# NF4 decode in a fused transformer kernel: two bounds at a time by rounding to eight-bit whole numbers, and new engine orders

## The edit

The bounds are taken in pairs. A line through two neighbouring bounds is rounded to an eight-bit whole number by the write of the result, so it is -1, 0 or 1 (or further out). A second pass makes of it a line with the first step at 0 and both steps at 1, and a clip at 0 and at the sum of both completes it. On ScalarE the two passes are Identity with an int8 output and Relu, for five pairs; the upper clip is done by VectorE in the instruction that accumulates. VectorE also compares with the one bound that stands alone. GpSimd makes two pairs in six passes and one add. The orders of all five engines are rewritten (not shown; for example, SyncE's now begins "i1 k1 l1 o1 q1" where it was "i12 k2 q2"), and two buffers share memory with others (`ones` with `wg`, `rot_a` and `rot_b` with `cutc` and `cutc2`).

```diff
-def sign_shift(bound):
+def stair(low, high, rising, fused):
     f = np.float32
-    b = f(bound)
-    above = np.nextafter(b, f(2))
-    for i in range(1, 4096):
-        s = f(1 + i / 1024)
-        low, high = f(s * b), f(s * above)
-        shift = np.nextafter(low, f(9))
-        if low < shift < high and float(s) * float(b) < float(shift) < float(s) * float(above):
-            return float(s), float(shift)
-    raise ValueError(bound)
+    up = lambda b: np.nextafter(f(b), f(2))
+    points = [(low, -1), (up(low), 0), (high, 0), (up(high), 1)] if rising else [(low, 1), (up(low), 0), (high, 0), (up(high), -1)]
+    slope = 1.0 / (float(f(high)) - float(f(low))) * (1 if rising else -1)
+    ulps = np.arange(-400, 401)
+    scale = (f(slope) + ulps * np.spacing(f(slope))).astype(np.float32)[:, None]
+    middle = -0.5 * (float(f(low)) + float(f(high))) * slope
+    shift = (f(middle) + ulps * np.spacing(f(middle))).astype(np.float32)[None]
+    right = np.ones((ulps.size, ulps.size), bool)
+    for value, whole in points:
+        if fused:
+            made = (f(value).astype(np.float64) * scale.astype(np.float64) + shift.astype(np.float64)).astype(np.float32)
+        else:
+            made = (f(value) * scale).astype(np.float32) + shift
+        right &= np.rint(made) == whole
+    found = np.argwhere(right)
+    assert len(found), (low, high)
+    a, b = found[np.abs(found - ulps.size // 2).sum(1).argmin()]
+    return float(scale[a, 0]), float(shift[0, b])
...
-POOLED = (1, 5, 9, 13)
-SIGNED = tuple(k for k in range(N_LEVELS) if k not in POOLED)
-N_SIGNS = len(SIGNED) - 1
-STEEP = 2.0 ** 60
-UNIT = 0.5 * NF4_RISES[SIGNED[0]]
-def half_rise(k):
-    return 0.5 * NF4_RISES[k] / UNIT
-LEAST = NF4_CODE[0] / UNIT + sum(half_rise(k) for k in SIGNED)
+ALONE = 0
+UNIT = NF4_RISES[ALONE]
+class Pair:
+    def __init__(self, bound, fused):
+        self.above = bound > 6
+        inner, outer = (bound, bound + 1) if self.above else (bound, bound - 1)
+        low, high = min(inner, outer), max(inner, outer)
+        self.scale, self.shift = stair(NF4_BOUNDS[low], NF4_BOUNDS[high], self.above, fused)
+        self.first, self.second = NF4_RISES[inner] / UNIT, NF4_RISES[outer] / UNIT
+        self.top = self.first + self.second
+OUTERMOST = Pair(13, True)
+PARTS = [Pair(11, True), Pair(6, True), Pair(4, True), Pair(2, True)]
+POOLED = [Pair(7, False), Pair(9, False)]
+N_PARTS = len(PARTS)
+N_STEPS = N_PARTS + 1
+PART_RING = 4
...
-        sign, pooled = sb("sign", [P, SIGN_RING, WIDEST], BF16), sb("pooled", [P, 2, WIDEST])
-        slope = sb("slope", [P, 2, WIDEST])
-        shift = sb("shift", [P, N_LEVELS])
+        whole, whole_out, whole_pool = sb("whole", [P, 2, WIDEST], I8), sb("whole_out", [P, WIDEST], I8), sb("whole_pool", [P, 2, WIDEST], I8)
+        part, pooled, second = sb("part", [P, PART_RING, WIDEST]), sb("pooled", [P, 2, WIDEST]), sb("second", [P, WIDEST])
         absmax, inv = sb("absmax", [P, 2, WIDEST // BLOCK]), sb("inv", [P, 2, WIDEST // BLOCK])
-        shifts = [sign_shift(b) for b in NF4_BOUNDS]
...
+        rot_a, rot_b = (t[:].rearrange("p a b -> p (a b)")[:, 0:D].rearrange("p (h t) -> p h t", h=GROUP) for t in (cutc, cutc2))
...
             def rises():
-                levels = len(POOLED)
-                names = ["slope 0", "slope 1", "clip 0", "clip 1"]
-                for j in range(2, levels):
-                    names += [f"slope {j}", f"add {j - 1}", f"clip {j}"]
-                names.append(f"add {levels - 1}")
-                steps = len(names) - 1
                 yield
                 for n in range(len(CODE_TILES)):
-                    v_n, sum_n = tile_v(n), pooled_part(n)
-                    def made(name):
-                        return steps * n + names.index(name) + 1
-                    def slope_of(j):
-                        factor, at = shifts[POOLED[j]]
+                    _, a, b = CODE_TILES[n]
+                    lines = [pooled_part(n), second[:, 0:b - a]]
+                    wholes = [whole_pool[:, t, 0:b - a] for t in (0, 1)]
+                    def made(i):
+                        return 6 * n + i
+                    for t, pair in enumerate(POOLED):
                         yield
-                        if j == 0:
+                        if t == 0:
                             pool.wait_ge(s_scaled, n + 1)
-                            if n:
-                                pool.wait_ge(s_pooled, n)
-                        elif j == 2:
-                            pool.wait_ge(s_pool_step, made("clip 0"))
-                        elif j > 2:
-                            pool.wait_ge(s_pool_step, made(f"add {j - 2}"))
-                        pool.tensor_scalar(tile_slope(n, j % 2), v_n, factor * STEEP, -at * STEEP, ALU.mult, ALU.add).then_inc(s_pool_step, 1)
-                    def clip(j):
-                        rise, low = NF4_RISES[POOLED[j]] / UNIT, 0.0 if j else LEAST
+                        pool.tensor_scalar(wholes[t], tile_v(n), pair.scale, pair.shift, ALU.mult, ALU.add).then_inc(s_pool_step, 1)
+                    for t, pair in enumerate(POOLED):
                         yield
-                        if j == 0 and n >= 2:
+                        if t == 0 and n >= 2:
                             pool.wait_ge(s_added_pool, n - 1)
-                        pool.wait_ge(s_pool_step, made(f"slope {j}"))
-                        t = tile_slope(n, j % 2)
-                        pool.tensor_scalar(t if j else sum_n, t, low + rise, low, ALU.min, ALU.max).then_inc(s_pool_step, 1)
-                    def add(j):
+                        if t == 1 and n:
+                            pool.wait_ge(s_pooled, n)
+                        pool.wait_ge(s_pool_step, made(1 + t))
+                        pool.tensor_scalar(lines[t], wholes[t], pair.second, pair.first, ALU.mult, ALU.add).then_inc(s_pool_step, 1)
+                    for t, pair in enumerate(POOLED):
                         yield
-                        pool.wait_ge(s_pool_step, made(f"clip {j}"))
-                        pool.tensor_tensor(sum_n, sum_n, tile_slope(n, j % 2), ALU.add).then_inc(s_pooled if j == levels - 1 else s_pool_step, 1)
-                    yield from slope_of(0)
-                    yield from slope_of(1)
-                    yield from clip(0)
-                    yield from clip(1)
-                    for j in range(2, levels):
-                        yield from slope_of(j)
-                        yield from add(j - 1)
-                        yield from clip(j)
-                    yield from add(levels - 1)
+                        pool.wait_ge(s_pool_step, made(3 + t))
+                        pool.tensor_scalar(lines[t], lines[t], pair.top, 0.0, ALU.min, ALU.max).then_inc(s_pool_step, 1)
+                    yield
+                    pool.wait_ge(s_pool_step, made(6))
+                    pool.tensor_tensor(lines[0], lines[0], lines[1], ALU.add).then_inc(s_pooled, 1)
...
-            def signs():
+            def parts():
                 yield
                 load_tile(0)
                 yield
                 act.wait_ge(in_dft, 16)
                 for n in range(1, V_RING):
                     load_tile(n)
-                act.wait_ge(s_shift, 1)
                 for n in range(len(CODE_TILES)):
-                    for k in range(N_SIGNS):
-                        yield
-                        if k == 0:
-                            act.wait_ge(s_scaled, n + 1)
-                        before = N_SIGNS * n + k - SIGN_RING
-                        if before >= 0:
-                            m, j = divmod(before, N_SIGNS)
-                            act.wait_ge(s_step, steps_made(m, j))
-                        act.activation(tile_sign(n, k), tile_v(n), ACT.Sign, bias=shift[:, SIGNED[k + 1]:SIGNED[k + 1] + 1], scale=shifts[SIGNED[k + 1]][0]).then_inc(s_sign, 1)
+                    for k in range(N_PARTS + 1):
+                        if k < N_PARTS:
+                            yield
+                            if k == 0:
+                                act.wait_ge(s_scaled, n + 1)
+                            if N_PARTS * n + k >= 2:
+                                act.wait_ge(s_part, N_PARTS * n + k - 1)
+                            act.activation(tile_whole(n, k), tile_v(n), ACT.Identity, bias=PARTS[k].shift, scale=PARTS[k].scale).then_inc(s_whole, 1)
+                        if k:
+                            yield
+                            before = N_PARTS * n + k - 1 - PART_RING
+                            if before >= 0:
+                                act.wait_ge(s_step, steps_made(*divmod(before, N_PARTS)))
+                            act.wait_ge(s_whole, N_PARTS * n + k)
+                            act.activation(tile_part(n, k - 1), tile_whole(n, k - 1), ACT.Relu, bias=PARTS[k - 1].first, scale=PARTS[k - 1].second).then_inc(s_part, 1)
                     if n + V_RING < len(CODE_TILES):
```

(87 more changed lines are left out.)

## The program it belongs to

```python
def nf4_quant_dequant(w):
    flat = w.reshape(-1, BLOCKSIZE)          # 64
    absmax = jnp.max(jnp.abs(flat), axis=1, keepdims=True)
    normalized = flat / jnp.where(absmax == 0, 1.0, absmax)
    bounds = (NF4_CODE[:-1] + NF4_CODE[1:]) * 0.5
    idx = jnp.searchsorted(bounds, normalized)
    return (NF4_CODE[idx] * absmax).reshape(shape)
dq1 = nf4_quant_dequant(w1)
dq2 = nf4_quant_dequant(w2)
dq3 = nf4_quant_dequant(w3)
gate = jnp.einsum('bsd,hd->bsh', x, dq1)
up = jnp.einsum('bsd,hd->bsh', x, dq2)
h = jax.nn.silu(gate) * up
return jnp.einsum('bsh,dh->bsd', h, dq3)
```

## The kernel as it stood

| | |
|---|---|
| time, median of 3 runs | 406.92 us (404.4 to 408.53) |
| span of the profiled execution, slowest core | 408.3 us |
| spans of the 8 cores | 398.9 to 408.3 us |
| TensorE busy, weight load busy | 327.5 us, 246.1 us |
| VectorE busy | 352.2 us |
| ScalarE busy | 297.9 us |
| GpSimd busy | 317.4 us |
| bytes moved by DMA | 57.82 MB, 142 GB/s on the mean |

### Its profile

One profiled execution on the slowest core, in us unless ns is written; L12 is line 12 of the kernel. 1 busy time (PEld: TensorE's weight loads), 2 busy tenths in 40 slices (PEclk: granted clock), 3 DMA queues, 4 the chain that ended last, 5 costly groups with the idle time before them and its releaser, 6 DMA issues. The chain is left out here.

```text
span 408.3 us, 5426 instructions; the slowest of 8 cores (398.9 to 408.3 us)
## 1 busy us (share of the span) xinstructions
PE 327.5 (80%) x1710; PEld 246.1 (60%) x1718; DVE 352.2 (86%) x471; ACT 297.9 (73%) x532; POOL 317.4 (78%) x251
## 2 busy tenths in 40 slices
PE   0848688788999988976568958778978898849997
PEld 0446468776678753544257658766646643339987
DVE  2499899998869999998798997999999998899973
ACT  0833759999999989775148376968997689957760
POOL 1976899897979999989725976689999769866960
PEclk9999999898888888877657868989999888857887
DMA  7994435879997328421140313672945424000000
GB/s 180 287 313 118 140 80 198 268 191 268 310 333 225 111 75 254 120 74 51 51 154 2 103 54 110 216 241 80 283 160 185 154 103 138 3 0 0 2 2 26
DMA packets 16796, 57.82 MB, mean 142 GB/s; under 512 B 4992, under 2 KB 6528, under 8 KB 12416
## 3 DMA queue, kind: packets, MB, share of 16 engines
q1 hardware_dynamic: 14320, 48.89, 38.8%
q10 hardware_dynamic: 2448, 8.59, 6.7%
HBM read 57.21 MB, written 0.26 MB: 141 GB/s over the span
## 5 line engine op out<-in xcount | busy, mean ns | idle before, releaser
L1228 DVE SCALAR_TENSOR_TENSOR ps<-sign,ps 128x1024 f32<-128x1024 bf16 (+1 forms) x170 | 201.8, 1187 | 14.9 <-ACT ps L958 3.1
L941 ACT ACTIVATE sign<-v,shift 128x1024 bf16<-128x1024 f32 (+1 forms) x170 | 183.4, 1128 | 8.6 <-DVE ps L1228 6.1
L559 POOL TENSOR_TENSOR pooled<-pooled,slope 128x1024 f32<-128x1024 f32 (+1 forms) x51 | 116.0, 2275 | 3.1
L545 POOL TENSOR_SCALAR slope<-v 128x1024 f32<-128x1024 f32 (+1 forms) x68 | 69.1, 1016 | 6.6 <-POOL pooled L559 2.2
L576 PE MATMUL ps<-xnT,q_ring 128*128 128x128 f32 x512 | 68.9, 300 | 0.2 <-ACT xnT L831 0.2
L576 PE MATMUL ps<-o_ring,oT 128*128 128x512 f32 x128 | 67.9, 681 | 0.9 <-ACT oT L882 0.8
L576 PEld LDWEIGHTS ps<-xnT,q_ring 128*128 128x128 f32 x512 | 67.4, 216 | 0.7 <-ACT xnT L831 0.7
L516 POOL TENSOR_TENSOR v<-v,inv 128x1024 f32<-128x1024 f32 (+1 forms) x17 | 31.4, 1848 | 34.7 <-DVE inv L1213 34.7
L554 POOL TENSOR_SCALAR slope<-slope 128x1024 f32<-128x1024 f32 (+1 forms) x51 | 51.4, 1009 | 3.0
L576 PEld LDWEIGHTS ps<-o_ring,oT 128*128 128x128 f32 x128 | 26.3, 216 | 30.1 <-issue 27.9
L958 ACT ACTIVATE ps<-v,shift 128x1024 f32<-128x1024 f32 (+1 forms) x17 | 18.7, 1098 | 14.2 <-DVE u L1239 9.1
(11 more groups left out here) (178 smaller groups left out, 485.8 us busy)
## 6 DMA issues: line engine op xcount, KB each, us to landing
q_ring<-in_q SPq DMA_DIRECT2D x16, 1024.0 KB, 8.7
o_ring<-in_o SPq DMA_DIRECT2D x16, 1024.0 KB, 8.0
kv_ring<-in_kv SPq DMA_DIRECT2D x16, 512.0 KB, 4.6
v<-in_gates ACTq DMA_DIRECT2D x11, 512.0 KB, 6.8
v<-in_downs ACTq DMA_DIRECT2D x4, 512.0 KB, 3.5
region<-in_w SPq DMA_DIRECT2D x1, 1024.0 KB, 12.0
region<-in_wb SPq DMA_DIRECT2D x1, 1024.0 KB, 7.7
v<-in_downs ACTq DMA_DIRECT2D x2, 352.0 KB, 3.3
```

The lines of the kernel that those rows point to most:

```text
L545: pool.tensor_scalar(tile_slope(n, j % 2), v_n, factor * STEEP, -at * STEEP, ALU.mult, ALU.add).then_inc(s_pool_step, 1)
L559: pool.tensor_tensor(sum_n, sum_n, tile_slope(n, j % 2), ALU.add).then_inc(s_pooled if j == levels - 1 else s_pool_step, 1)
L941: act.activation(tile_sign(n, k), tile_v(n), ACT.Sign, bias=shift[:, SIGNED[k + 1]:SIGNED[k + 1] + 1], scale=shifts[SIGNED[k + 1]][0]).the ...
L1228: dve.scalar_tensor_tensor(tile_sum(n), tile_sign(n, k), half_rise(SIGNED[k + 1]), tile_sum(n), ALU.mult, ALU.add).then_inc(s_step, 1)
```

## Expected

The prediction took VectorE to set the decode's pace, with TensorE's 80% busy time limiting the gain. From 407 us it took off 8 for the last stretch and 10 for TensorE's earlier idle time: 389 us, range 374 to 403.

## Measured

The kernel now needs 2.1% more time.

The changed kernel takes 415.49 us (median of five runs, 414.82 to 418.85) where the kernel before takes 406.92 us. The ratio is 1.0212, with a 95% interval of 1.0157 to 1.0267: it is slower, by about 2%. The forecast was 389 us.

What follows compares the result with a forecast made beforehand.

Steps and rivals of the forecast that it cites:

- way to the other side: ScalarE becomes the decode's bottleneck, its paired dependent passes preceding copies TensorE awaits: 422 us; chance of slower 0.10.
- 85 fewer accumulations of VectorE: In the decode, five of ten accumulations go in each of 17 tiles, at 1187 ns each: 101 us.
- GpSimd's adds: In the decode, one add a tile in place of three, 34 fewer at 2275 ns: 77 us less.
- not 19: In the decode, ScalarE makes ten passes a tile instead of eleven, 17 fewer at 1128 ns: 19 us less.
- eight-bit operands cost no more than float ones: In the decode, eight-bit outputs and inputs were taken to cost what the float passes cost.
- the last accumulations: In the last stretch, half of VectorE's decode accumulations in the chain that ended last go: 8 us.
- half of the 20.8 us from 160 to 240 us: TensorE's idle time behind the decode there, shared with other waits; half taken as won, 10 us.

## Afterwards

### Why the prediction was wrong

The prediction said 389 us, faster, and the kernel took 415.49 us, 2.1% slower than the 406.92 us before.

**The main cause: the rewritten engine orders, not the decode.** With the new decode whole, its steps put in the places of the old ones and all else in the orders of before, the kernel took 374.4 us, 8.4% less than before (ratio 0.9158, 0.9063 to 0.9252); with the rewritten orders it took 415.5 us. The orders cost 41 us and the decode brings 32 us. The sum of the prediction, 407 - 8 - 10 = 389, had no term for the orders, though the change rewrote all five: they stood only in its way to the other side, as what might put ScalarE's passes ahead of copies, with a chance of 0.10 for slower. That is the step that failed. Without the new orders the forecast would have been 15 us too high.

**Where the orders lose.** The two kernels can be cut at the same events: the first norm, the second residual sum, the sums behind the first large attention and ahead of and behind the last attention, and the end. Between these, 28 us go at the start, 8 in the middle (between the two attentions) and 17 in the last attention, and 10 come back in the first large attention, mostly by TensorE's clock, which was 0.97 there against 0.79. At the start SyncE issues 4.5 MB of weights ahead of the inputs, and VectorE has the conversion of a mask, which was not used before 107.9 us in the kernel before, in front of the first norm: the norm begins at 35.96 us, not at 7.13. A start made late in this way with nothing else changed took the old kernel to 439.6 us, 31 us more than the 408.9 that it took unchanged on the same chip, so there it reaches the end in full. In the last attention TensorE stands idle 23.9 us in place of 10.0; its largest wait there, 10.5 us in place of 4.0, is for the rotated queries, an add on GpSimd, and two adds that stand behind a whole decode tile make 6.4 us of it. The rest of that loss, and the 8 us of the middle, where TensorE is idle 27.2 us in place of 16.5, are spread over several waits, and no run isolated one.

**Mending the start alone wasn't enough.** With the input loads ahead again the changed kernel took 406.1 us (ratio to before 0.9952, 0.9897 to 1.0006), with the mask conversion moved back as well 408.7 us in one run. There the first norm was 30 us earlier and the first residual sum 11.5 us. VectorE still met the mask early, and TensorE waited until 39.4 us for key and value weights, which SyncE issues behind 4.5 MB of others, in front of a transpose whose input was ready at 33.8 us; the transpose came at 42.9 us. With the loads alone put back it came at 42.3, held by the norm that waits for the mask, so the second repair gained nothing there.

**The work removed was sized well.** 85 fewer accumulations of VectorE were forecast at 101 us: it was busy 201.8 us with them and is now busy 80.8 and 19.9, 101.1 us less. GpSimd's adds fell from 116.0 to 38.7 us, as forecast (77). ScalarE fell by 29 us, not 19, because each pass is shorter too: 1030 ns with an eight-bit output, against 1128. That eight-bit operands cost no more than float ones held on ScalarE and GpSimd, the two engines that have them here.

**What that work is worth was sized too small, and in the wrong stage.** The prediction took 8 us from the last accumulations, though it had counted only 7.6 us of TensorE's idle time there, and half of the 20.8 us from 160 to 240 us. In the old orders the decode brought 32 us. The two profiled runs lie 37 us apart. The kernel before in the first large attention, in the last attention and in the tail (columns: busy us of PE, PEld, DVE, ACT, POOL, then granted clock, DMA share, GB/s):

```profile
54.70:173.10 118.40, 107.07 (x573) 80.20 (x573) 105.63 (x113) 110.07 (x226) 105.88 (x77) 0.85 0.68 208
...
237.60:358.50 120.90, 98.70 (x514) 71.49 (x522) 111.38 (x135) 101.07 (x194) 98.97 (x77) 0.88 0.45 146
358.50:408.30 49.80, 41.67 (x268) 39.91 (x268) 39.04 (x42) 27.79 (x35) 28.73 (x25) 0.74 0.02 6
```

With the new decode in the old orders, 21 of the 37 us come in the last attention (120.9 to 99.5 us), where VectorE was busy 111 of 121 us and is then busy 80 of 99.5; 2.6 us come ahead of the first large attention and 4.8 in the middle. In the first large attention only 2 come: TensorE is busy 110 of 116 us there at a granted clock of 0.79, though VectorE's work fell from 106 to 68 us. On four cores of the same execution, at 0.95 to 0.97, that stage took 107 to 110 us, where four cores of the kernel before, at 0.94 to 0.96, took 117 to 118. Another 7 us come in the tail, where the granted clock was 0.74 and is then 0.92; six cores of the kernel before, at 0.89 to 0.93, took 47.4 us for it against 43.2, so some 4 of the 7 aren't the clock. An engine's busy time near the length of a stage was the better sign than the idle time of the engine it feeds, as long as the fed engine was not itself near that length.

**The way named for the other side happened only in part.** It was ScalarE as the bottleneck of the decode, with its passes in front of TensorE's copies. ScalarE is busy 65% of the span and did not become the bottleneck. VectorE does wait 42.6 us for its parts, but only 4.1 us for the same parts in the old orders, so that wait too belongs to the orders and not to the two dependent passes. But passes in front of copies are there: TensorE's idle time ended by a result of ScalarE is 29.6 to 31.8 us on the eight cores of the changed kernel, against 15.9 to 21.8 with the same decode in the old orders (19.1 to 33.1 in the kernel before). How much of it reaches the end no run shows.

### What to carry to other kernels

When a change comes with a rewritten instruction order, price the order apart from the work: read what each engine does first, what that waits for, and when its result is first used. A conversion needed at 108 us in front of a norm at 7 us, and 4.5 MB of loads in front of the inputs, stand in the first dozen entries of two orders. To test such a change, put the new work into the old places: that one run told 32 us won and 41 lost apart, while the repair of the loads alone gave back 9 us and by itself told nothing of what the decode is worth. Local repairs need not add up: two of the order's faults held the same transpose, each to 42 or 43 us.

### What the runs showed of the hardware

A ScalarE pass of 128x1024 took 1161 ns as Sign from a float tile to bfloat16 with its bias in a tile, and 1061 ns as Identity to int8, 1057 ns as Relu from int8, with the bias as a number. The Trainium skill, "ScalarE: Activation LUTs", section "What ACT_TABLE_LOAD costs", gives about 93 ns for each pointer operand of an activation; the 100 ns here agree, though function and types changed with it. GpSimd's pass to int8 took 1045 ns, where its float one took 1048, and VectorE's accumulation of a float part 1227 ns, where that of a bfloat16 sign took 1226.

In the kernel before, cores with a mean granted clock from 0.79 to 0.92 had spans of 398 to 410 us. With the new decode a core's span followed the clock more closely: in the old orders it was 355.4 us at 0.942 and 373.2 us at 0.866, and with the input loads put back in the changed kernel 391.4 us at 0.891 and 408.1 us at 0.828. So once VectorE is relieved, TensorE's clock weighs more in a core's time. That is read from many cores side by side; no run changed the clock alone.
